# Rows of a 2 MB adjacency load in another order in HBM, in a two-layer graph attention kernel on eight cores

**Profile.** How to read it: one execution, slowest core, us unless ns; L and a number is a source line. 1 busy time by engine, 2 the same in 40 slices (tenths; PEclk the granted TensorE clock), 3 DMA queues, 4 the chain that set the end, 5 groups by cost and what they waited for, 6 DMA issues and landing times.

```text
span 863.0 us, 21828 instructions; the slowest of 8 cores (856.8 to 863.0 us)
## 1 busy us (share of the span) xinstructions
PE 732.7 (85%) x9391; PEld 701.2 (81%) x9391; DVE 637.5 (74%) x1117; ACT 657.8 (76%) x717; POOL 158.1 (18%) x211
## 2 busy tenths in 40 slices
PE   2688977987888889999879869899999979898892
PEld 0587877887878879899878769899998878897892
DVE  4999767657675676975775477885888567988797
ACT  2868766876768779889678768879998877998860
POOL 3865301002111120110210020110211020020000
PEclk9899997999979999999999999999999999999996
DMA  6999999999999999999999999999999999999600
GB/s 128 75 86 86 86 87 86 87 87 86 84 88 87 86 87 87 86 87 84 88 87 86 87 87 85 86 84 87 86 87 87 88 84 87 82 86 87 58 2 12
DMA packets 20543, 70.99 MB, mean 82 GB/s; under 512 B 3552, under 2 KB 3680, under 8 KB 20320
## 3 DMA queue, kind: packets, MB, share of 16 engines
q0 software_dynamic: 18432, 67.12, 93.2%
q1 hardware_dynamic: 1792, 2.43, 1.0%
q10 hardware_dynamic: 224, 0.07, 0.1%
HBM read 270.66 MB, written 0.26 MB: 314 GB/s over the span
## 4 chain that ended last, share of the span: by engine, by line
DMA 52%; PE 23%; DVE 17%; issue 4%; POOL 1%; ACT 1%; SPq 0%; DVEq 0%; POOLq 0%
DMA adj_sb<-adj_t 47%; PE acc L565 22%; DVE plus_sb L822 4%; DMA own_adj<-adj_t 3%; DVE minus_sb L815 2%; DMA x_sb<-x_rows 2%; DVE stage L863 2%; DVE stage L877 1%; ACT minus_sb L710 1%; DVE plus L992 1%; DVE stage L880 1%; POOL stage L321 1%; DVE sums L870 1%; DVE w_pair L1092 1%; DVE stage L876 0%
## 5 line engine op out<-in xcount | busy, mean ns | idle before, releaser
L710 ACT ACTIVATE minus_sb<-u_rows,uv 128x1024 int8<-128x1024 f32 (+1 forms) x576 | 562.3, 1045 | 115.6 <-PE acc L565 103.4
L565 PE MATMUL acc<-plus,plus_sb 128*128 128x195 bf16 x4480 | 440.3, 251 | 94.1 <-DVE plus_sb L822 89.7
L565 PEld LDWEIGHTS acc<-plus,plus_sb 128*128 128x128 fp8e4 x4480 | 386.3, 99 | 120.0 <-issue 113.4
L565 PE MATMUL acc<-minus,minus_sb 128*128 128x130 f16 x4544 | 316.0, 222 | 0.0
L565 PEld LDWEIGHTS acc<-minus,minus_sb 128*128 128x128 fp8e4 x4544 | 289.1, 99 | 0.6
L815 DVE TENSOR_TENSOR minus_sb<-minus_sb,adj_sb 128x1024 int16<-128x1024 int16 x224 | 162.9, 730 | 144.8 <-DMA adj_sb<-adj_t 133.7
L822 DVE TENSOR_TENSOR plus_sb<-adj_sb,minus_sb 128x1024 int16<-128x1024 int16 x224 | 158.2, 707 | 14.9 <-PE acc L565 14.9
L399 POOL DMA_DIRECT2D adj_sb<-adj_t x112 | 60.4, 540 | 593.5 <-DVE plus_sb L822 545.3
L710 ACT ACTIVATE minus_sb<-u_rows,other_uv 128x1024 int8<-128x1024 f32 x48 | 51.7, 1141 | 8.7 <-PE acc L565 8.1
L815 DVE TENSOR_TENSOR minus_sb<-minus_sb,own_adj 128x1024 int16<-128x1024 int16 x60 | 45.5, 765 | 14.7 <-DMA own_adj<-adj_t 10.6
L822 DVE TENSOR_TENSOR plus_sb<-own_adj,minus_sb 128x1024 int16<-128x1024 int16 x56 | 39.6, 707 | 7.2 <-PE acc L565 7.1
(11 more groups left out here) (165 smaller groups left out, 382.0 us busy)
## 6 DMA issues: line engine op xcount, KB each, us to landing
adj_sb<-adj_t POOLq DMA_DIRECT2D x112, 512.0 KB, 28.8
own_adj<-adj_t POOLq DMA_DIRECT2D x16, 512.0 KB, 26.5
x_sb<-x_rows SPq DMA_DIRECT2D x1, 1024.0 KB, 15.7
x_sb<-x_rows SPq DMA_DIRECT2D x1, 768.0 KB, 8.6
x_sb<-x_rows SPq DMA_DIRECT2D x1, 256.0 KB, 4.1
out<-stage SPq DMA_DIRECT2D x1, 256.0 KB, 3.0
a_row<-a_row ACTq DMA_DIRECT2D x1, 64.0 KB, 5.3
w_ext<-w SPq DMA_DIRECT2D x2, 16.0 KB, 11.8
```

The lines of the kernel that those rows point to most:

```text
L565: ins = nc.tensor.matmul(acc[:, bank + b // per_bank, place:place + cols], masks[:, j, column:column + P], parts[:, first + j, :, :].rearr ...
L710: ins = nc.scalar.activation(rows_view(t, minus_slot(t))[:, j, :], row, ACT.Sign, bias=v)
```

**Starting point.**

- median of 3 runs: 861.93 us (861.09 to 864.04)
- the profiled execution: 864.8 us
- span of its slowest core (core 2): 863.0 us
- spans of all cores: 856.8 to 863.0 us
- granted TensorE clock, mean by core: 0.965 to 0.976
- PE, VectorE, ScalarE, GpSimd busy: 85%, 74%, 76%, 18% of the span
- DMA of core 2: 70.99 MB written, 20543 packets
- HBM read, core 2: 270.66 MB

**Computes.**

```python
# x: (8192, 64) float32, adj: (8192, 8192) int32 of 0 and 1
def gat(h, adj, u, v, slope):              # u = h @ a[:64], v = h @ a[64:]
    e = u + v.T
    e = jnp.where(e > 0, e, slope * e)
    p = jax.nn.softmax(jnp.where(adj > 0, e, very_negative), axis=1)
    return p @ h

x = layernorm(x + relu(gat(x, adj, ..., slope=0.2)))
h = x @ W
x = layernorm(x + elu(gat(h, adj, ..., slope=0.01)))
```

**Change tried.** The rows of each load are stored in another order in HBM, and the access pattern of the load follows. Partition 8e + k (e from 0 to 15, k from 0 to 7) had its 16 KB at place 8e + k of the load's 2 MB; now it lies at place 16k + e. What arrives in SBUF is the same. The reordering is done on the host before the launch.

```diff
                 pool.dma_start(to.rearrange("p j i -> p (j i)").bitcast(FP8),
-                               adj_t[n * P:(n + 1) * P, :]).then_inc(adj_loaded[n % LOADS], 16)
+                               adj_t[n * P:(n + 1) * P, :].rearrange("(k e) x -> e k x", e=16))\
+                    .then_inc(adj_loaded[n % LOADS], 16)
...
-            "adj_t": adj_t.reshape(GROUPS * BATCHES * P, JB * GN),
+            "adj_t": np.ascontiguousarray(adj_t.reshape(GROUPS * BATCHES, 16, P // 16, JB * GN).transpose(0, 2, 1, 3))
+            .reshape(GROUPS * BATCHES * P, JB * GN),
```

**After the run.** New time over old: 0.9941, so faster.

The kernel with the change takes 857.9 us (median of 5 runs, 856.41 to 858.72), the kernel before 862.15 us (median of 5, 861.09 to 864.04): ratio 0.9941, 95% interval 0.9919 to 0.9963. The medians are 4.25 us, or 0.5%, apart; each ratio in this document is worked out, with its interval, from the executions that were not in the chip's slower state, and need not be the quotient of two medians.

The account below looks back on a forecast made before the run. The prediction took the adjacency loads, limited by memory, to bound the kernel: 128 x 6.1 us is about 781 us, a 0.6% better rate saves 4.7 us, and 861.9 - 4.7 gives about 857 us, range 838 to 869 us.

Parts of the forecast that it names:

- the loads bound the kernel and their queue never runs dry: Adjacency loads: 128 set the pace, DMA engines busy throughout between 100 and 800 us, about 781 us of loading.
- its waiting: GpSimd at the load buffers: 545.3 us of waiting for a free one costs nothing while four loads are under way.
- the memory and not the issue or the DMA engine is the limit: Adjacency loads: eight cores read 2.75 TB/s together, so memory was taken as limit; the 540 ns issue stays hidden.
- The reason for the gain: Reads of a load: one 256 KB stretch instead of 16 places 128 KB apart may be served better; faster 0.42.
- The way to the other side: Adjacency loads: neighbouring reads or 256 KB jumps collide, costing 1% of the rate, 7.8 us; slower 0.23.
- The size: Loading time: 4.7 us saved out of about 781 us, all of it on the path that sets the end.
- the 0.6% by which the rate was to rise: Adjacency loads: a rate 0.6% better takes 4.7 us off about 781 us of loading.
- the compute could take somewhat faster loads: Compute behind the loads: PE works 78.75 us in a mean of 90 us, VectorE waits 133.7 us for loads.
- PE would cap a gain over 3%: PE in two stretches: 94 to 95% busy, so it would limit any gain over 3%.
- The range: Whole kernel: 838 to 869 us around a forecast of 857 us; faster 0.42, same 0.35, slower 0.23.
- the sum: Whole kernel: 128 x 6.1 us is about 781 us of loading; 861.9 - 4.7 is about 857 us.
- the prediction's own slow case: Whole kernel: colliding reads cost 1% of the load rate, 7.8 us, giving 870 us; slower 0.23.

**Why the prediction was right in its number and half wrong in its reason.**

The main cause: the loads of the adjacency set the end, and in the new order the memory gives slightly more. In the profiled pair the reads of the mean core rose from 334.5 to 338.1 GB/s, the last load landed 8.7 us earlier, and the mean span fell by 8.6 us. A load has 16 shares of eight partitions, each with one row of 16 KB a partition. What the faster layouts have in common is that a share no longer reads its eight rows one behind the other: with the shares 128 KB apart, as in the kernel before, and jumps of 2 MB from row to row, the time fell by as much (ratio 0.9905). It is not that the 16 shares now read side by side. Why the jumps help isn't shown.

Point by point:

- That the loads bound the kernel and their queue never runs dry: right but for one stretch. The DMA engines were full before and after (busy share 1.02 in the stretches between 300 and 400 and between 600 and 700 us), and the earlier landing of the last load came out at the end in full; the stretch behind it stayed 47 us. Between 540 and 560 us the slowest core of the changed kernel was short of loads in flight (share 0.90 and 0.91), because GpSimd waited up to 22.6 us for a free buffer: there its waiting did cost something.
- That the memory and not the issue or the DMA engine is the limit: borne out. The quickest packet (16 KB read) took 624 ns in every layout, while the mean went from 773 to 881 ns with the order of the rows in HBM, with the same packets and bytes (on different chips, which made 3 ns between two traces of the old order). A kernel with the pattern's form and the 518 ns issue of the change, but each share read on as before (with an unused row behind it), had a ratio of 0.9993. With the shares 16 MB apart the cores of a pair were slow together (1131 and 1130 us, 1062 and 1061 us, beside pairs at 936 to 953 us), so two cores draw on one memory.
- The reason for the gain, that 16 neighbouring rows read at one time are served better: wrong. With shares 1 MB apart and jumps of 128 KB the ratio was 0.9922, against 0.9924 for the change on the same chip. With shares 128 KB apart, as in the kernel before, and jumps of 2 MB it was 0.9905. With shares 16 KB apart, as in the change, and jumps of 2 MB it was 1.0259.
- The way to the other side, that an engine's jumps from row to row cost where it read on before: wrong in sign for this layout. The jumps go with the gain. Jumps of 32 KB, over one row, gave a ratio of 0.9957 on a further chip (0.9929 to 0.9986), by the middle value about half of it. But the fear was not empty: the layout with 16 KB between shares and 2 MB jumps did lose 2.6%.
- The size: 4.7 us foretold, 4.25 us measured. That they are so close is luck: the 0.6% by which the rate was to rise rested on no row, as the prediction itself said (the rows don't show how much), and the 1% of its way to the other side rested on none either. In the profiled pair the rate rose by 1.1% on the mean core (334.5 to 338.1 GB/s), probably in part because that execution of the kernel before was slower than all its timed ones (864.8 us against 861.09 to 864.04). The slowest core's last load landed at 809.1 us where the mean core's did at 804.6, after the stretch without a free buffer and a dip to 77 and 82 GB/s in two slices of 21 us; its span fell by 6.4 us, and the median of the runs by 4.25. On another chip the change gave 6.0 us (864.95 to 858.94 us, ratio 0.9924, interval 0.9905 to 0.9944).
- That the compute could take somewhat faster loads: right for a gain of this size, PE went from 94.31 to 95.59 us in the stretch from 600 to 700 us, and VectorE still waited 126.9 us for loads. That PE would cap a gain over 3% was not put to the test.
- The range, 838 to 869 us: its lower end is a gain of 24 us that no term of the sum comes near, and its upper end shuts out the 870 us of the prediction's own slow case, to which side it gave a chance of 0.23.

What stays open is why the jumps help and why one kind of them hurts. These layouts were as fast as the change or nearly: shares 16 KB apart with jumps of 256 KB, 128 KB with 2 MB, 1 MB with 128 KB. One reading that fits these and the layouts that lost is that the rows under way at one time should differ in the middle part of the address, between 256 KB and 1 MB: with 16 KB and 2 MB all rows of a load agree there, and with 16 MB and 16 KB as the distance the shares differ there not much either. It is a guess: it was not tried by itself, and with the change the 16 shares differ there only when they are not at the same row; the map of addresses to the memory's parts, which DMA engine reads which rows, and which rows the two cores of a pair read at one moment, are in no trace. That an engine works off one share in order is assumed, and the distances between the shares mean what they say only if it does. Nor does the guess tell why reading on inside 128 KB stretches was 0.6 to 1.0% slower than the good layouts.

The Trainium skill, DMA: Bandwidth & Descriptors, section Latency and other measured facts, has rates that fall where the rows of a copy lie at large powers of two apart (512 KiB to 8 MiB), and come back, measured at 4 MiB, with 4 KiB of padding. Those are copies between HBM tensors; here the loads go to SBUF. Rows 2 MB apart in a share were among the fastest here with 128 KB between the shares (0.9905) and 2.6% slower with 16 KB. A padding of 16 KB behind each share, 144 KB in place of 128 KB, changed nothing (0.9993), and with 16 MB between shares and a padding of 16 KB the kernel was 12% slower (977.84 us against 871.75); the measurement decides for this kernel.

**What to carry to other kernels.**

Where loads fill all DMA engines on all cores and set the end, the order of the rows in HBM is worth trying: it costs nothing on the device and moved the time from 0.6 to 1.0% faster to over 10% slower with the same packets. Don't choose it by nearness, and try more than one pair of distances, since two layouts that both jump 2 MB lay 3.5% apart (0.9905 and 1.0259). Read the spans of all cores and of many executions, and not one profiled pair: this pair gave 8.6 us on the mean core and 6.4 us on the slowest, the medians 4.25 us, and 25 executions on another chip 5.5 us on the mean core and 6.2 us on the slowest. Where the rate dips, look at the DMA engines' share before blaming the memory.

**What the hardware showed that was not expected.**

- The order of 16 KB rows moved the mean packet from 773 to 881 ns and the reads of a core from 338 to 294 GB/s (on different chips; two traces of the old order on two chips differ by 3 ns and 3 GB/s).
- Long jumps made the packets more even: on one chip, with 2 MB jumps and 128 KB between shares, one packet in a hundred took 1330 ns or more, with the old order 1500 ns, while fewer ran at the floor of 624 to 630 ns (33% against 40%). The mean fell only from 785.2 to 783.0 ns, which makes 2.3 us of the 5.6 us by which the last load landed earlier; that the evenness gave the rest was not shown.
- The pattern in three dimensions that can't be read straight on was issued in 518 ns, where the plain one took 540 ns; it gained nothing, as the issue was hidden.
- With the shares 16 MB and 16 KB apart the same program took from 966.64 to 1132.49 us from one execution to the next, with the cores of a pair within 10 us of each other and the pairs up to 195 us apart (1130.7 and 935.9 us).
